# Two attention branches over 32 sequences: block-diagonal weight products, reordered first tasks, 8 KB runs in the stacked reads, row DMAs issued ahead of the seeds

**Profile.** How to read it: one execution, slowest core, us unless ns; L and a number is a source line. 1 busy time by engine, 2 the same in 40 slices (tenths; PEclk the granted TensorE clock), 3 DMA queues, 4 the chain that set the end, 5 groups by cost and what they waited for, 6 DMA issues and landing times.

```text
span 1470.8 us, 36318 instructions
## 1 busy us (share of the span) xinstructions
PE 1383.2 (94%) x14486; PEld 1082.9 (74%) x14486; DVE 1145.5 (78%) x2353; ACT 1002.7 (68%) x1585; POOL 590.6 (40%) x615
## 2 busy tenths in 40 slices
PE   4689999999999999999999999999999999999985
PEld 3557777777777777777777787777777877777653
DVE  6777787887979797897979788797878879787623
ACT  2147777777777777777777677777777777777762
POOL 4333334453443345434343544434354433433112
PEclk9589999999999999999999999999999999999998
DMA  7756766666665665766665465766655566666100
GB/s 147 127 109 124 118 118 110 112 106 99 116 119 113 115 117 100 100 114 125 114 115 118 102 115 86 127 117 111 127 103 111 93 120 114 118 109 113 17 3 14
DMA packets 204853, 155.81 MB, mean 106 GB/s; under 512 B 32606, under 2 KB 200126, under 8 KB 204622
## 3 DMA queue, kind: packets, MB, share of 16 engines
q1 hardware_dynamic: 186254, 151.91, 56.8%
q10 hardware_dynamic: 18432, 1.58, 1.5%
HBM read 82.72 MB, written 67.11 MB: 102 GB/s over the span
## 4 chain that ended last, share of the span: by engine, by line
PE 70%; DVE 17%; ACT 8%; issue 4%; POOL 1%; DMA 0%; ACTq 0%; DVEq 0%; POOLq 0%
PE ps L216 23%; PE psm L216 17%; PE pse L216 14%; PE psv L216 10%; DVE R L719 5%; ACT PT L1082 3%; PE ps L321 2%; DVE rt L781 2%; ACT pse L1086 2%; DVE th L831 1%; PE ps L387 1%; ACT th L1159 1%; ACT th L1128 1%; DVE th L843 1%; DVE xs L647 1%
## 5 line engine op out<-in xcount | busy, mean ns | idle before, releaser
L719 DVE TRANSPOSE_TENSOR_REDUCE R<-psm 128x32 f32<-128x1024 f32 x384 | 478.6, 1246 | 132.7 <-PE psm L216 131.1
L1082 ACT ACTIVATE PT<-pse 128x1024 f32<-128x1024 f32 x384 | 392.6, 1022 | 206.5 <-PE pse L216 206.5
L1086 ACT ACTIVATE pse<-maskb 128x512 f32<-128x512 bf16 x510 | 285.5, 592 | 8.1
L216 PE MATMUL pse<-qsB,ks 98*128 98x512 f32 x768 | 214.4, 401 | 7.8 <-ACT pse L1086 7.8
L1274 POOL TENSOR_TENSOR ts_<-ts_,pA 128x512 f32<-128x512 f32 x32 | 37.3, 1166 | 443.1 <-DVE pA L653 443.1
L216 PE MATMUL psm<-qsB,ks 96*128 96x512 f32 x512 | 180.2, 413 | 3.0 <-DVE R L719 2.9
L216 PEld LDWEIGHTS pse<-qsB,ks 98*128 98x128 f32 x768 | 137.0, 189 | 56.4 <-issue 17.6
L1282 POOL TENSOR_TENSOR tc_<-tc_,ts_ 128x512 f32<-128x512 f32 x64 | 82.4, 1288 | 198.3 <-DVE ts_ L673 198.3
L216 PEld LDWEIGHTS psm<-qsA,ksA 96*128 96x128 bf16 x1536 | 96.2, 99 | 56.4 <-issue 27.7
L216 PE MATMUL psm<-qsA,ksA 96*128 96x128 bf16 x1536 | 120.5, 222 | 16.9 <-DVE R L719 8.1
L216 PE MATMUL pse<-qsA,ksA 98*128 98x128 bf16 x1536 | 126.0, 220 | 9.5 <-ACT pse L1086 8.3
(11 more groups left out here) (191 smaller groups left out, 2651.1 us busy)
## 6 DMA issues: line engine op xcount, KB each, us to landing
scrB<-pB SPq DMA_DIRECT2D x32, 1536.0 KB, 5.9
qsB<-scrB SPq DMA_DIRECT2D x384, 128.0 KB
scrA<-pA SPq DMA_DIRECT2D x32, 384.0 KB, 2.3
qsA<-scrA SPq DMA_DIRECT2D x192, 64.0 KB
ksA<-scrA SPq DMA_DIRECT2D x192, 64.0 KB
xs<-in_x SPq DMA_DIRECT2D x16, 256.0 KB, 8.1
out<-zz SPq DMA_DIRECT2D x16, 256.0 KB, 4.5
qsB<-same SPq DMA_DIRECT2D x64, 16.0 KB
```

What stands on the lines that cost most here:

```text
L216: return e.matmul(o, l, r, start=start, stop=stop, skip_group_check=True)
L719: e.tensor_reduce(red, MX[:].rearrange("p i (c q) -> p (i c) q", q=32), AX.X, ALU.max, apply_transpose=True).then_inc(s_mr, 1)
L1082: e.activation(PT[g % 4], EX[:], ACT.Exp, scale=(8.0 ** -0.5, 0.125)[br]).then_inc(s_pt, 1)
L1086: e.activation(EX[:, i].rearrange("p (h q) -> p h q", h=4), bc(maskb[:], 4), ACT.Copy).then_inc(s_sd, 1)
```

**Timings so far.**

| what | value |
|---|---|
| median of three runs | 1475.55 us (1475.48 to 1475.7) |
| the profiled execution | 1472.63 us |
| its span, first to last instruction | 1470.8 us |
| PE busy | 1383.2 us (94%) |
| DVE busy | 1145.5 us (78%) |
| ACT busy | 1002.7 us (68%) |
| POOL busy | 590.6 us (40%) |
| TensorE clock, mean | 0.978 |
| DMA | 155.81 MB in 204853 packets, mean 106 GB/s |

**Reference program.**

```python
def reference(x, ...):
    xn = _layernorm(x)
    return x + _L0_attn_ref(xn, Wq, bq, Wk, bk, Wv, bv, Wm, bm) + _L0_ffn_ref(xn, ...)

def _L0_attn_ref(x, ...):            # branch 0
    q, k, v = heads(Wq, bq), heads(Wk, bk), heads(Wv, bv)      # 16 heads of 8
    probs = softmax(mask(q @ k.T / 8 ** 0.5))
    return (probs @ v) @ Wm + bm

def _L0_ffn_ref(x, ...):             # branch 1, then experts
    h = _rmsnorm(x, w_ln1)
    q = h @ Wq                        # 16 heads: 32 plain, 32 rotary
    lat, k_rope = split(h @ Wkva)     # latent of 16, one rotary key of 32
    k = concat(lat @ Wkvb, rope(k_rope)); v = lat @ Wkvb
    x = x + softmax(mask(q @ k.T / 8)) @ v @ Wo
    return x + moe(_rmsnorm(x, w_ln2))
```

**Modification.** Five things change, in the kernel's order.

- **Folds.** The 16 products of `setup_wn` and `setup_wvo` become 4 each: four heads stand below each other on 128 partitions, against a block-diagonal factor with 64 columns. The factor is loaded once, as 128 x 256, and serves both. The scaling that follows also puts the heads last.
- **Order of the first tasks.** On VectorE `setup_stack(0)` goes first, `stats(1)` follows `stats(0)`, the first normalization `prep_n(0)` moves from GpSimd to VectorE, `setup_values` and `stats2(1)` move ahead of `prep_xlo(0)`, and `prep_blo(0)` ahead of `setup_masks`. On GpSimd the powers for batch 1 come ahead of the first memset, and `prep_n(1)` comes right after `prep_r1(0)`; the second memset stays behind `prep_rlo(0)`. ScalarE runs `setup_stack(0)` first. In the turn `c` = -1 the experts' weights, `setup_stack(1)` and the folds go to other steps.
- **Columns.** The host orders the columns of `Wq`, `Wk`, the rotary weights and their tables with the heads innermost, and `scrA` gets the partition as third axis, so that a stacked read takes one run of 8 KB for each partition it writes. The write of `scrA` then goes in runs of 512 bytes.
- **First reads in halves.** For batch 0 the reads of `scrA` are issued for heads 0 to 7 first, with a semaphore of their own, then for 8 to 15: 24 DMAs in place of 12.
- **Row DMAs.** ScalarE issues the two row DMAs between the exponential and the seeds.

```diff
-        scrA = [nc.dram_tensor(f"scrA{i}", (128, 3, 2, S), BF16).ap() for i in range(2)]
+        scrA = [nc.dram_tensor(f"scrA{i}", (3, 2, 128, S), BF16).ap() for i in range(2)]
...
                 if br == 0:
-                    w.wait_ge(d_ar[b % 2], 192 * (b // 2 + 1))
+                    if b or u >= 3:
+                        w.wait_ge(d_ar[b % 2], 192 * (b // 2 + 1))
+                    else:
+                        w.wait_ge(d_a0, 192)
...
             def setup_wn():
                 bk, f = claim(w, now, 0, "wn")
                 w.wait_ge(d_w[1], 96)
-                for h in range(H):
-                    t = mm(bk[:, 16 * h:16 * h + 16], raw[:, h, :], raw2[:, h, :], h == 0, h == H - 1)
+                for g in range(4):
+                    t = mm(bk[:, 64 * g:64 * g + 64], raw[:, g, :], raw2[:, g, :], g == 0, g == 3)
...
                     if c == -1:
-                        if k == 6:
+                        if k == 1:
                             setup_wvo()
-                        if k == 7:
+                        if k == 3:
                             setup_wvt()
-                        if k == 8:
+                        if k == 5:
                             setup_row()
...
+            def prep_n(b):
+                c = slice(2 * (b % 6), 2 * (b % 6) + 2)
+                w.wait_ge(s_pw2, 1)
+                step(e.tensor_tensor(sm[:, 5, c], sm[:, 1, c], sm[:, 4, c], ALU.mult))
+                after()
+                for i in range(2):
...
+            setup_stack(0)
             stats(0)
+            stats(1)
             stats2(0)
+            prep_n(0)
             setup_qk()
+            setup_values()
+            stats2(1)
             prep_xlo(0)
-            setup_stack(0)
             prep_a0(0)
             prep_a1(0)
             setup_a()
-            setup_values()
+            prep_blo(0)
             setup_masks()
-            prep_blo(0)
             prep_v(0)
             prep_rope(0, 0)
             prep_rope(0, 1)
             prep_kk(0)
-            stats(1)
-            stats2(1)
...
                     if c == -1:
-                        if k == 4:
+                        if k == 0:
+                            setup_experts(0)
+                        if k == 1:
                             setup_stack(1)
-                            setup_experts(0)
+                        if k == 2:
+                            setup_experts(1)
+                            setup_wvo()
+                        if k == 3:
+                            setup_wvt()
                         if k == 5:
-                            setup_experts(1)
                             setup_experts(2)
-                        if k == 6:
+                            setup_row()
+                        if k == 7:
                             setup_rest()
-                            setup_wvo()
-                        if k == 7:
-                            setup_wvt()
-                        if k == 8:
-                            setup_row()
...
                 e.activation(PT[g % 4], EX[:], ACT.Exp, scale=(8.0 ** -0.5, 0.125)[br]).then_inc(s_pt, 1)
+                if row:
+                    max_row(*row)
                 if g % 3 and g + 1 < 12 * NB:
...
             stats(0)
             stats2(0)
-            prep_n(0)
+            stats(1)
+            stats2(1)
             e.memset(qsA[0][:], 0.0).then_inc(s_zq, 1)
             prep_r0(0)
             prep_r1(0)
+            prep_n(1)
             prep_rope(0, 0)
             prep_rope(0, 1)
             prep_rlo(0)
             e.memset(qsA[1][:], 0.0).then_inc(s_zq, 1)
-            stats(1)
-            stats2(1)
-            prep_n(1)
...
-                e.dma_start(scrA[s], pA[:]).then_inc(d_aw[s], 16)
+                e.dma_start(scrA[s].rearrange("x q p t -> p (x q) t"), pA[:].rearrange("p x q t -> p (x q) t")).then_inc(d_aw[s], 16)
...
-                for q, dst, order in ((0, qsA[s], (0, 0, 0, 1, 1, 2)), (1, ksA[s], (0, 1, 2, 0, 1, 0))):
-                    for r, part in enumerate(order):
-                        e.dma_start(dst[8 * r:8 * r + 8, :, :], scrA[s][:, part, q, :].rearrange("(h d) t -> d h t", d=8)).then_inc(d_ar[s], 16)
+                for h, n, done in ((0, 16, d_ar[s]),) if b else ((0, 8, d_a0), (8, 8, d_ar[0])):
+                    for q, dst, order in ((0, qsA[s], (0, 0, 0, 1, 1, 2)), (1, ksA[s], (0, 1, 2, 0, 1, 0))):
+                        for r, part in enumerate(order):
+                            e.dma_start(dst[8 * r:8 * r + 8, h:h + n, :],
+                                        scrA[s][part, q].rearrange("(d h) t -> d h t", d=8)[:, h:h + n, :]).then_inc(done, 16)
...
-                        src = scrB[s][6 * x + 2 * kd + hh].rearrange("(h r) t -> r h t", r=16)
+                        src = scrB[s][6 * x + 2 * kd + hh].rearrange("(r h) t -> r h t", r=16)
```

More of the change, by code:

```diff
@@ L150, in build @@
         s_rm, s_cc = sem("s_rm"), sem("s_cc")
[L152 removed]
+        s_st1, s_pw1, s_st2, s_pw2, s_xn, s_xt = (sem(n) for n in ("s_st1", "s_pw1", "s_st2", "s_pw2", "s_xn", "s_xt"))
         s_pa0, s_ra, s_pa1, s_pa2 = (sem(n) for n in ("s_pa0", "s_ra", "s_pa1", "s_pa2"))
@@ L474, in setup_wvo @@
                 bk, f = claim(w, now, 1, "wv")
-                w.wait_ge(d_w[2], 64)
+                w.wait_ge(d_w[2], 48)
                 w.wait_ge(d_w[3], 192)
-                for h in range(H):
-                    t = mm(bk[:, 16 * h:16 * h + 16], raw3[:, h, :], raw2b[:, h, :], h == 0, h == H - 1)
+                for g in range(4):
+                    t = mm(bk[:, 64 * g:64 * g + 64], raw3[:, g, :], raw2[:, g, :], g == 0, g == 3)
                 t.then_inc(f, 1)
@@ L1072, in prep_rot, with exp_unit @@
                 e.activation(pB[:, 0, 1:3], tc_[:].rearrange("p a x t -> p x a t"), ACT.Copy).then_inc(s_pb1, 1)
-            def exp_unit(br, b, u):
+            def exp_unit(br, b, u, row):
                 g = unit(br, b, u)
@@ L1180, in _ @@
                     br, u = divmod(k, 6)
-                    if c == -1 and k == 4:
-                        setup_stack(1)
                     if k == 1:
@@ L1198, in _ @@
                         prep_nope(n2)
+                    if c == -1 and k == 4:
+                        setup_stack(1)
                     if k == 6 and odd and moe:
@@ L1221, in _ @@
                     if body:
-                        exp_unit(br, c, u)
+                        exp_unit(br, c, u, (1, c) if k == 2 else (0, n1) if k == 7 and n1 < NB else None)
                     if k == 0 and before:
                         evict(1, c - 1, 1)
-                    if k == 2 and body:
-                        max_row(1, c)
-                    if k == 7 and n1 < NB:
+                    if k == 7 and n1 < NB and not body:
                         max_row(0, n1)
@@ L1254, in stats2 @@
                 w.wait_ge(s_st2, b + 1)
-                step(e.tensor_tensor(sm[:, 4, c], sm[:, 7, c], half[:, 0:2], ALU.pow))
+                t = e.tensor_tensor(sm[:, 4, c], sm[:, 7, c], half[:, 0:2], ALU.pow)
+                if b:
+                    step(t)
+                else:
+                    t.then_inc(s_pw2, 1)
             def prep_n(b):
@@ L1464, in layout @@
     a = {"x": f[A + "x"].reshape(-1, 128)}
-    for n in ("Wq", "Wk", "Wv", "Wm"):
+    heads_last = np.arange(128).reshape(16, 8).T.reshape(-1)
+    a["Wq"], a["Wk"] = f[A + "Wq"][:, heads_last], f[A + "Wk"][:, heads_last]
+    for n in ("Wv", "Wm"):
         a[n] = f[A + n]
-    a["cols"] = np.stack([f[A + "bq"], f[A + "bk"], f[B + "w_ln1"], f[B + "w_ln2"], f[A + "bv"]], axis=1)
+    a["cols"] = np.stack([f[A + "bq"][heads_last], f[A + "bk"][heads_last], f[B + "w_ln1"], f[B + "w_ln2"], f[A + "bv"]], axis=1)
     a["bm"] = f[A + "bm"].reshape(1, 128)
     wq = f[B + "Wq"].reshape(128, 16, 64)
-    a["WnT"] = wq[:, :, 0:32].transpose(2, 1, 0)
-    a["Wx"] = np.concatenate([wq[:, :, 32::2].reshape(128, 256), wq[:, :, 33::2].reshape(128, 256)], axis=1)
-    a["WkvbT"] = f[B + "Wkvb"].reshape(16, 16, 32).transpose(2, 1, 0)
-    a["WoN"] = f[B + "Wo"].reshape(16, 64, 128)[:, 0:32, :].transpose(1, 0, 2)
+    a["WnT"] = wq[:, :, 0:32].reshape(128, 4, 4, 32).transpose(2, 3, 1, 0).reshape(128, 4, 128)
+    pairs = wq[:, :, 32:].reshape(128, 2, 8, 16, 2)
+    a["Wx"] = pairs.transpose(0, 4, 1, 3, 2).reshape(128, 512)
+    blocks = np.zeros((4, 32, 4, 4, 16), np.float32)
+    for j in range(4):
+        blocks[j, :, :, j, :] = f[B + "Wkvb"].reshape(16, 4, 4, 32)[:, :, j, :].transpose(2, 1, 0)
+    a["WkvbT"] = blocks.reshape(128, 4, 64)
+    a["WoN"] = f[B + "Wo"].reshape(4, 4, 64, 128)[:, :, 0:32, :].transpose(1, 2, 0, 3).reshape(128, 4, 128)
     kv = f[B + "Wkva"]
```

31 lines of the change are left out of this document (18 added, 13 removed).

**Outcome.** Change in run time: -0.71%.

| | before | after |
|---|---|---|
| median of the runs, us | 1475.51 (1474.93 to 1475.7) | 1464.61 (1463.77 to 1466.6) |
| ratio of the times, 95% interval | | 0.9929 (0.9911 to 0.9946) |
| profiled execution / its span, us | 1472.63 / 1470.8 | 1464.32 / 1462.3 |
| first reduction starts at, us | 39.38 | 30.85 |
| first exponential starts at, us | 91.48 | 81.80 |

The change makes the kernel 10.9 us faster by the medians; a second set of five runs gave 1463.08 against 1474.97. The forecast was 1467.0, with a range of 1461.5 to 1471.5, and the time lies in it. The first reduction came at 30.85 where 30.9 was forecast, and the profiled span at 1462.3, the very sum.

The account below looks back on a forecast made before the run. TensorE was taken to bound 110 to 1380 us (busy 1247.4 of 1270), leaving the first 88 us to win. First reduction -8.5, turn 0, steady turns 0: 1475.55 - 8.5 = 1467.0 us, range 1461.5 to 1471.5.

Parts of the forecast that it names:

- Folds, first normalization, first reads: Start of kernel: folds give 0.38 us, normalization brings the last residual 1.0 us earlier, first half of reads lands near 28.5.
- The stall: Turn `c` = -1: a VectorE instruction of `setup_experts(0)` is blocked until GpSimd's second memset ends, +5.3 us (0 to 5.85).
- up to the first reduction -8.5: Kernel start: the first reduction comes at about 30.9 us where it was 39.38, counted in full as -8.5 us.
- the turn 0: Turn `c` = -1: 33.45 + 5.3 + 4.93 + 4.7 = 48.4 us, as long as before, so about 0.
- The wait for `read_b(0)`: Turn `c` = -1: branch 1's first unit waits for reads landing at 58 to 59; with neighbouring waits 4.7 us (0 to 10.0).
- Removed waits: Turn `c` = -1: VectorE's waits of 2.73 us for batch 1's transposed input and 2.81 us for ScalarE's copy go.
- Steady turns 0: Loop turns: TensorE's work stays, seeds start some 0.1 us later, covered by 0.59 us, so 0.
- The slower rival: Steady turns: row DMA issues run in series with the seeds, which come 1.13 us late; 1484.4 us, chance 0.05.
- 8 KB runs: Rival, turn `c` = -1: long runs double the read rate and the stall misses; up to 4.4 us more, 1462.6, chance 0.16.
- `prep_n(1)` on GpSimd: Rival, before the first reduction: 3.2 us beside VectorE's splits blocks `setup_a`, up to 3 us; 1469.5 us, chance 0.13.
- The gain was not given back: Rival, turn `c` = 0: batch 1's stacked reads are late and hold it where it was; 1475.5 us, chance 0.04.
- From span to median: Whole kernel: profiled span 1470.8 becomes 1462.3 us, and the same difference goes to the median, giving 1467.0 us.

Follow-up runs that it names:

- short memset run: Changed kernel with GpSimd's memsets written as 32-bit numbers and the second moved behind `prep_n(1)`; also called the stall away: 1464.44 us.
- second profile: The changed kernel run once more without any edit, as the measure for other runs: 1463.08 us, first exponential at 81.17.
- old places: Changed kernel with only the steps dealt out in the turn `c` = -1 put back where they were before the change: 1464.62 us.

**Why the prediction came out right, and where it was right by luck.**

- **Folds, first normalization, first reads.** 8 instructions took 1.80 us (forecast 1.75). The first memset starts at 11.40 (11.7), the last residual ends at 18.28 (18.7), `prep_kk(0)` at 30.93 (30.7); the reads start at 21.09 (22.0), and TensorE's unit at 29.00 (landing near 28.5). Each term held within 1 us.
- **The stall** held: 5.68 us in the named place. The short memset run agrees: with the memset gone the same instruction ends with `prep_rlo`. The Trainium skill, "SBUF — State Buffer", section "Who interferes with whom", has the rule for it, that the second of the two waits for the whole of the first; 5.68, 5.77, 3.31 and 2.10 us in four kernels all end within 0.1 us of GpSimd's instruction. The two longest sit through two instructions of GpSimd that follow each other without a gap: in the changed kernel VectorE's starts at 32.02 beside the subtraction (31.82 to 34.17) and ends with the memset.
- **The step that failed** is the split of the sum: "up to the first reduction -8.5, the turn 0". The run without halves moved the first reduction by 5.0 us and the first exponential by 0.0, so at least 5.0 of the 8.5 us are worth nothing. I had seen the stall as a cost of 5.3 us inside the turn, but what stands in front of it counts only up to the memset's end, and that gave 0.43 us (38.05 to 37.62). The gain lies behind it: from there to the first exponential 53.43 us became 44.18. Nor is the stall the only such point: with it out of the way the next reductions came 4.4 us earlier and the first exponential 0.7, because then TensorE waits for `qsB`. That the sum up to the first exponential (-9.7) came near the forecast -8.5 is partly luck: two terms with the wrong meaning, -8.5 and +5.3, belong together.
- **The wait for `read_b(0)`**, part of 4.7 us and with a landing at 58 to 59, was not there in the first profile: the reads landed at 56.14, and the issue stood at 41.98, not near 46. What was wrong is "their bytes are the same, so I leave it near 46". By the record of landings, all reads of `scrA` were in by 31.18 (37.36 before), the two copies of 480 KB by 37.83 (42.36) and the write of `scrB` by 41.96 (46.25), and the issue waits for that write. In the second profile TensorE did wait, for 0.93 us. What the sum put here came back elsewhere: 6.50 us idle in the last stretch against the 4.93 I had carried over from the earlier trace rows. That is TensorE's clock. The waits stand ahead of the same three reductions, 1.14, 1.61 and 2.17 us before, 2.17 each after; one of the units, first before, at clock 1.00, then after, at 0.50:

```profile
79.00 1.23 PE L216 MATMUL psm<-qsB,ks 96*128 96x512 f32 x4 [1.42 <-DVE R L719]
```

```profile
67.91 2.08 PE L217 MATMUL psm<-qsB,ks 96*128 96x512 f32 x4 [3.33 <-DVE R L734]
```

- **The turn as a whole.** Its idle time was 9.10 us against 9.6, so it came out 1.1 us shorter than forecast (47.26, not 48.4). That the reads are a bound of nearly the same length was right; the runs with the stall away and with the old places show it, as soon as VectorE is faster.
- **Removed waits.** Undoing the statistics' place costs 3.9 us, undoing folds and places together 4.2: 8.1 of the 9.7 us at the first exponential, if these two add. The remaining 1.6 were not taken apart; the new place of the first normalization and of ScalarE's first tasks was never undone.
- **Steady turns 0.** The seeds start 0.1 us later, as estimated, and that is covered. But the cover is smaller than the 0.59 us I took: at the turn near 884 us the lead falls by 0.97 where the seeds are 1.16 late and by 0.62 where they are 0.82 late, so 0.19 or 0.20 are covered there. What none of the rows I read shows is that an issue can be long; the trace of before has two, of 1.30 and 1.38 us, and in the changed kernel the longest took 2.16. They cost 1.2 us in the first profile, 0.4 in the second. The slower rival's price, late seeds, is real and rare, but not for its reason: the queue does issue while the exponential runs. With wide reads it was frequent, and the lead fell by 4.4 and 3.2 us.
- **The other rivals.** 8 KB runs do not pay: undone alone, they cost nothing. Wider reads do raise the rate; whether by their partitions, by their size or by being fewer, that run can't tell, since it made 2 DMAs of 96 partitions and 768 KB out of 12 of 16 partitions and 128 KB. (The Trainium skill, "SBUF — State Buffer", section "Can I just issue two DMAs to hit both halves?", says that the ports are chosen by the partition span of a single transfer and that two transfers can't be fused; 146 GB/s with six reads of 16 partitions for each half against 219 with one of 96 go the way it says, though they don't prove it.) `prep_n(1)` on GpSimd did not block `setup_a`: 5.61 us from 16.80, and 5.67 from 18.20 before. The gain was not given back.
- **From span to median.** That the span of 1462.3 is exact is luck: 9.68 us were won up to the first exponential and 0.35 in the units behind it, 0.99 were lost in the steady turns and 0.56 behind the last reduction, which nobody took apart. The median came 2.4 us lower than forecast. It lies 0.3 us above its profiled execution, where before it lay 2.9 above. That goes with the granted clock. Of the 41 runs of before listed with the experiments, the seven with a mean granted clock of 0.978 or more took 1473.62 to 1474.56 us, the 25 with 0.973 to 0.975 took 1474.73 to 1476.72, and the profiled execution of 1472.63 had 0.978. What sets the clock of one execution stays open.

**What to carry to other kernels.**

A piece of time saved counts from the point where the chains meet: look for an instruction whose end does not depend on its start, and test the point by delaying one chain on purpose. Then look for a second chain that the delay has left alone. Where two chains are nearly as long, shortening one shows nothing and both together show all; and parts of a change that cost nothing when undone one at a time may still be worth their sum. A DMA issue ahead of work that others wait for is only as cheap as its longest issue.

**What the hardware showed that I had not expected.**

- GpSimd's memset goes by elements, not by bytes: 3.51 us for 98 x 4096 numbers of 16 bits, 1.80 for the same bytes as 2048 numbers of 32 bits.
- With one DMA over 96 partitions for each half the traffic was 219 GB/s (44 to 51 us), with six over 16 partitions each it was 146 (44 to 55 us); with it the DMA engines were busy for 0.45 of the steady turns, for the same 112 GB/s, where they had been for 0.57.
- The issue of two short DMAs on ScalarE's queue takes 1.13 us nearly always, but up to 2.46 in one turn of the kernel with the old column order. With the wide reads and the rows in front of the seeds 12 of 32 issues of `qsB`'s rows took over 1.3 us, with the same reads and the rows behind the seeds 3 of 32. With the narrow reads it was 1 in front and 3 behind. What makes an issue long was not tried.
- At one turn, near 884 us, the time lost to an issue is its length less 1.18 to 1.21 us in eleven profiles, for lengths from 1.13 to 2.31 us.
